# Reordering chunk 6's places, the powers and a key split at the end of layer 0's attention

**Trace summary.** One profiled execution on the slowest core, in us unless ns is written; L12 is line 12 of the kernel. 1 busy time (PEld: TensorE's weight loads), 2 busy tenths in 40 slices (PEclk: granted clock), 3 DMA queues, 4 the chain that ended last, 5 costly groups with the idle time before them and its releaser, 6 DMA issues.

```text
span 938.3 us, 20419 instructions
## 1 busy us (share of the span) xinstructions
PE 786.9 (84%) x6554; PEld 620.0 (66%) x6554; DVE 687.8 (73%) x1981; ACT 612.3 (65%) x2590; POOL 544.5 (58%) x786
## 2 busy tenths in 40 slices
PE   2698989888975499999678778789888889999997
PEld 1466666666653399998456556566666668888886
DVE  5688899987966434437499998898897685666665
ACT  2598889877842355435578888899996444444443
POOL 5256578887475301121556776865423867777775
PEclk9799999999976699999989999999999999999999
DMA  6998986477135642322554466256300000000000
GB/s 168 242 265 230 258 260 137 111 164 164 35 68 175 234 132 76 93 76 89 101 106 109 100 119 167 85 135 138 97 13 24 22 23 23 23 12 13 12 12 23
DMA packets 85138, 101.68 MB, mean 108 GB/s; under 512 B 8448, under 2 KB 70853, under 8 KB 84360
## 3 DMA queue, kind: packets, MB, share of 16 engines
q1 hardware_dynamic: 80936, 92.13, 38.4%
q0 software_dynamic: 4096, 8.25, 3.5%
HBM read 63.32 MB, written 45.99 MB: 117 GB/s over the span
## 4 chain that ended last, share of the span: by engine, by line
PE 40%; DVE 29%; ACT 11%; issue 10%; POOL 5%; DMA 2%; another core or an unknown queue 2%; SPq 0%; POOLq 0%; DVEq 0%; ACTq 0%
ACT exp L865 8%; DVE shift L1050 7%; PE psum L708 6%; PE psum L748 5%; PE psum L750 5%; PE psum L749 5%; DVE exp_T L1060 3%; DVE exp_T L1062 3%; DVE ln_stats L1032 2%; PE psum L591 2%; PE psum L578 2%; PE psum L696 2%; DVE inverse_spread L1073 2%; PE psum L697 2%
## 5 line engine op out<-in xcount | busy, mean ns | idle before, releaser
L865 ACT ACTIVATE exp<-psum,shift 128x120 f32<-128x120 f32 x1024 | 367.2, 443 | 76.6 <-DVE shift L1050 65.4
L865 ACT ACTIVATION_READ_ACCUMULATOR exp<-psum,shift 128x1 f32 x1024 | 275.9, 288 | 0.0
L578 PE MATMUL psum<-ident,exp 128*120 128x128 f32 x1024 | 162.8, 283 | 38.8 <-DVE exp_T L1062 20.8
L1050 DVE TENSOR_REDUCE shift<-psum 128x4 f32<-128x480 f32 x256 | 165.3, 647 | 32.6 <-PE psum L569 23.1
L1436 DVE SCALAR_TENSOR_TENSOR q_operand<-psum,comb,q_operand 128x256 f32<-128x256 f32 x256 | 111.5, 479 | 73.7 <-ACT q_operand L997 73.7
L1681 POOL TENSOR_TENSOR q_operand<-q_operand 128x512 f32<-128x512 f32 x95 | 125.3, 1319 | 57.8 <-DVE q_operand L1436 53.0
L578 PEld LDWEIGHTS psum<-ident,exp 128*120 128x120 f32 x1024 | 118.1, 141 | 59.2 <-DVE exp_T L1062 26.4
L997 ACT ACTIVATE q_operand<-psum 128x512 f32<-128x512 f32 x128 | 76.2, 599 | 114.7 <-PE psum L750 114.6
L1609 POOL DMA_INDIRECT got_rows<-scratch_y,slot_get x64 | 67.8, 1060 | 123.4 <-DMA scratch_y<-y_rows 106.4
L566 PE MATMUL psum<-neg_rows,const_bf 128*128 128x480 bf16 x256 | 98.4, 384 | 38.2 <-ACT exp L865 28.1
L569 PE MATMUL psum<-k_operand,q_operand 128*128 128x240 bf16 x512 | 97.6, 273 | 0.0
(11 more groups left out here) (177 smaller groups left out, 1668.6 us busy)
## 6 DMA issues: line engine op xcount, KB each, us to landing
k_operand<-scratch_k SPq DMA_DIRECT2D x32, 360.0 KB
q_operand<-scratch_q SPq DMA_DIRECT2D x30, 384.0 KB
scratch_q<-parts SPq DMA_DIRECT2D x15, 384.0 KB
scratch_k<-parts SPq DMA_DIRECT2D x14, 360.0 KB
scratch_xe<-in_zero_rows SPq DMA_DIRECT2D x8, 512.0 KB, 8.7
scratch_y<-in_zero_rows SPq DMA_DIRECT2D x8, 512.0 KB
scratch_q<-parts SPq DMA_DIRECT2D x15, 256.0 KB
scratch_k<-parts SPq DMA_DIRECT2D x14, 240.0 KB
```

What stands on the lines that cost most here:

```text
L578: ins = pe.transpose(ps[0:S2, T_BANKS[G % 2], u * S:(u + 1) * S], atts[l].expS[:, G % RING_E, u, :], ident[:, :])
L865: ins = act.activation(atts[l].expS[:, G % RING_E, u, :], ps[:, S_BANKS[G % 3], u * S2:(u + 1) * S2], ACT.Exp, bias=atts[l].shift[:, i % 2 ...
L1050: dve.tensor_reduce(atts[l].shift[:, i % 2, 4 * r:4 * r + 4], ps[:, S_BANKS[G % 3], 0:4 * S2].rearrange("p (h k) -> p h k", h=4), AX_X, AL ...
```

**Timings so far.**

- median of 3 runs: 940.13 us (939.58 to 942.54)
- profiled execution: 940.31 us, span 938.3 us, mean granted clock 0.949
- TensorE busy: 786.9 us (84%)
- VectorE busy: 687.8 us (73%)
- ScalarE busy: 612.3 us (65%)
- GpSimd busy: 544.5 us (58%)
- TensorE busy in 280 to 290, 290 to 300, 300 to 310, 310 to 320 us: 5.68, 4.83, 6.10, 0.00 us
- granted clock in the same four stretches: 0.66, 0.80, 0.67, 0.50

**Task.**

```python
x = x + tanh(g_xattn[0]) * L0_xattn(layernorm(x), ctx, ctx, fside, mask, ...)
x = x + tanh(g_ffn[0]) * L0_ffn(layernorm(x), ...)      # experts with a capacity
x = x + tanh(g_xattn[1]) * L1_xattn(layernorm(x), ctx, ctx, mask1, ...)
x = x + tanh(g_ffn[1]) * L1_ffn(layernorm(x), ...)

# L0_ffn: who goes where
probs = softmax(xf @ Wg); topv, topi = top_k(probs, 2)
oh = one_hot(topi.reshape(-1), e)
pos = sum(cumsum(oh, axis=0) * oh, axis=-1) - 1          # a running count over all tokens
keep = pos < cap
dest = where(keep, eidx * cap + pos, e * cap)
buf = zeros((e * cap + 1, d)).at[dest].set(xr)           # rows scattered to their experts
```

**Change tried.** Three edits in the order of the work; no operation is added or taken away.

- `start_slot`: the preparation of layer 1's second chunk (P = 9, of which layer 0 does the key alone) starts in slot 97 instead of 106, so its projection stands in slot 106 instead of 115, its split in slots 108 to 110 instead of 117 to 119, its stores in 111 to 115 instead of 120 to 124, and its fetch in 119 instead of 128.
- `NEXT0`, chunk 6 alone (behind slot 123): ranks in slot 135 instead of 134; taking the ranks, `positions` and `slots` in slot 140 instead of 136; sends from slot 141 instead of 140. Chunk 7's add stands in slot 138, its statistics in 139, its power in 140 and its root in 143.
- GpSimd's program: within a slot all powers come ahead of any chunk's `slots` and sends; before, they came in the order of the chunks. So chunk 6's power (slot 124) passes chunk 5's `slots` and chunk 4's last send.

```diff
--- before.py
+++ after.py
@@ -131,7 +131,7 @@
 
 def start_slot(l, P):
 
-    return ({1: 0, 2: 4} if l == 0 else {1: 0, 2: 0, 3: 0}).get(P, 16 * P - 38)
+    return ({1: 0, 2: 4, NCH + 1: 16 * NCH - 31} if l == 0 else {1: 0, 2: 0, 3: 0}).get(P, 16 * P - 38)
 
 
 
@@ -202,7 +202,7 @@
               ranks=15, take_ranks=17, positions=17, slots=17, send=18)
 
 NEXT0 = dict(stat=0, power=1, norm=4, turn=5, turned=6, gate=8, logits=10, top=10, one_hot=10, exp=11,
-             ranks=11, take_ranks=13, positions=13, slots=13, send=17)
+             ranks=12, take_ranks=17, positions=17, slots=17, send=18)
 TIGHT = dict(stat=0, power=1, norm=4, turn=7, turned=8, gate=11, logits=12, top=12, one_hot=13, exp=14,
              ranks=16, take_ranks=17, positions=17, slots=18, send=19, weigh=17, add_bo=20)
 
@@ -1645,9 +1645,10 @@
             if l == 0 and s % 16 == 2 and s // 16 + 1 < NCH:
                 masks(s // 16 + 1)
             for j in range(NCH):
+                if s - after_slot(j) == post_at(l, j)["power"]:
+                    powers(1, l * NCH + j)
+            for j in range(NCH):
                 o = s - after_slot(j)
-                if o == post_at(l, j)["power"]:
-                    powers(1, l * NCH + j)
                 if o == post_at(l, j)["norm"] and (l == 1 or j < ON_DVE):
                     normalise_rows(1, l * NCH + j, j)
                 if l == 0 and j < ON_DVE and o == post_at(l, j)["slots"]:
```

**Forecast.** One chain from chunk 7's residual add to its eight GpSimd sends was taken to set the end of layer 0's attention. Gain 0.2 less cost 0.3, plus a share of VectorE's stand, about 1 us off: 939.2 us (935.5 to 942.2).

**Outcome.** The edit cost 0.51% of the run time.

The change makes the kernel slower. In runs that alternate with the kernel before on one chip, the median is 946.87 us (943.88 to 948.75, 11 runs) against 941.94 us (939.58 to 943.34, 11 runs); the ratio is 1.0051, with a 95% interval of 1.0037 to 1.0064, or 4.8 us more. The profiled execution after has a span of 942.9 us against 938.3.

The account below looks back on a forecast made before the run.

Parts of the forecast that it names:

- the key's split: Early key's split in layer 0, moved nine slots sooner: the same work, about 0 us.
- The idle VectorE before 283.89 us: VectorE's 5.54 us stand while chunk 5's sends run: if tied to them, up to 1.3 us comes back.
- The late places: Chunk 6's places behind chunk 7's statistics: add 0.64 us sooner, spent by 2.19 us of places; about 0 us net.
- Chunk 6's eight sends: GpSimd loses chunk 6's early send at 290.62; one more send behind chunk 7's power costs 0.1 to 0.4 us.
- The other side: Slower case, 943 us: chunk 6's block holds back chunk 7's sends and the split collides; chance 0.13 slower by over 0.3%.
- a block of sends: In the slower case, chunk 6's eight sends, now one block, hold back chunk 7's sends; no separate size.
- a collision of the early split: In the slower case, the key's split collides with full engines nine slots sooner; no separate size.

**Why the prediction was wrong.**

The prediction gave 939.2 us (935.5 to 942.2) and 0.13 for slower by over 0.3%. Measured were 946.87 us against 941.94 for the kernel before, a ratio of 1.0051.

- **The failed step: the key's split was called the same work nine slots sooner, about 0.** It was priced as work that moves from one pair of slots to another, without asking what GpSimd had beside it in either place. This is the main cause of the loss. The change without the early split takes 1.0002 of the kernel before, with it 1.0051. With the whole change kept but GpSimd's three steps of the split (and the key's stores and fetch behind them) in their old slots, the kernel took 942.35 us against 941.74, a ratio of 1.0009, although the projection and the conversion stayed early. With the stores and the fetch alone put back it took 945.31 us against 940.25, a ratio of 1.0054. So it is GpSimd's three steps, 2.9 us of work, whose place costs some 4 us.
- **They cost in two ways.** In the slots that they left, they had kept chunk 4's sends apart. Without them seven sends follow each other (251.93 to 260.86 us), and VectorE, TensorE and ScalarE stand still inside that row, VectorE for 2.58 and 1.91 us. For the eight slots about it (exp_T of line 1060, once a slot, from number 112 to 120) VectorE needs 18.56 us instead of 17.14. With the whole change kept and each of those sends made to wait for the scores of the slot before its own, it needs 14.80 us, and the kernel takes 939.27 us against 940.25. In the slots that they came to, they run beside a small CAST on VectorE, which takes 1.83 us instead of 0.16 in the kernel with the powers and places moved but the split in its old slots; with the one-hot behind it that is 2.06 us. With the three steps back in their old slots the CAST takes 0.16 us again.
- **Why the parts don't add.** The early split alone costs 2.2 us, the late places 1.4 us, the powers first give 1.7 us: 1.9 us in all, against 4.8. The slot with the CAST is where two edits meet: between the exp_T ahead of it and the one behind it VectorE needs 2.63 us before and 2.75 with the early split alone, 1.96 with powers and places moved, but 4.01 with all three, since only with the powers first and the split early does VectorE come to the CAST just ahead of the key's steps. The prediction summed the edits one by one and had no such term.
- **The idle VectorE before 283.89 us was tied to the sends, as the prediction supposed, but the sign of the effect was wrong.** The prediction gave up to 1.3 us back, about 1 us in its sum, for chunk 5's sends ending 1.3 us sooner. With those sends held back behind the attention in the kernel before, the stand falls from 5.54 to 2.06 us. But the change moves the whole row of eight nearly as it is: counted from the same exp_T (number 124) it starts 0.55 us and ends 0.67 us sooner, and the stand grows to 6.48 us. The three slots with it (numbers 124 to 127) cost 0.93 us more, about 12.0 us in all kernels with the powers first and 11.1 or less in those without them while chunk 5's sends stand there. Why the order of powers lengthens it wasn't settled. One thing goes with it: chunk 4's last send, at 265.96 us before, now waits behind the power, and at 272.00 stands 3.81 us ahead of chunk 5's eight, where that distance was 7.80; no run moved it alone. The right reading of that row would have asked which other rows of sends the change makes or breaks.
- **The late places were read rightly, and mis-sized.** The add now starts as soon as the projection ends (291.47 and 2.05 us, then 293.55), and VectorE's places fill the wait for the power, so that the root starts 6.24 us behind the projection's start instead of 5.93: about no net gain, as predicted. Chunk 6's eight sends then reach chunk 7's, which was put at 0.1 to 0.4 us. Chunk 7's first send starts 17.82 us behind the projection's start in the full change and 17.85 in the kernel with the late places alone, against 17.15 before, so that term is 0.7 us. GpSimd's block starts 4.49 us behind the add instead of 3.73, as it now waits for the places (0.96 us) where it had waited for its own power.
- **The other side was named, and priced too low.** The prediction's way to a slower kernel was a block of sends and a collision of the early split, with 943 us. The collision was sought on full engines, though; it was on an engine that was far from full, GpSimd at 58%, and the block that cost most was chunk 4's, which the split's leaving made, not chunk 6's.
- **What isn't found.** The split adds 4.6 us to the other two edits by the ratios, and 3.6 us are found between exp_T 104 and 120, the 16 slots that hold the CAST and chunk 4's sends. The profiled executions also differ by 0.9 us ahead of the first exp_T (40.35 against 39.47 us), where no edit acts; that is taken as chance between executions and explains none of it.

The Trainium skill, "SBUF — State Buffer", section "Who interferes with whom", says that a cast of VectorE between SBUF tensors can take the port pair that it shares with GpSimd, and that then whoever issues first holds the pair for the whole instruction while the other is blocked. The trace agrees that one is blocked until the other ends: the CAST, 0.16 us where no step stands beside it, ends at 239.18 us, with GpSimd's step at 239.14, and with the early split alone at 238.36, the step at 238.34. It doesn't bear out who wins. In the full change the CAST starts at 237.35 us, 0.69 us ahead of the step, and is held all the same; a send of GpSimd was running then (236.90 to 238.01 us), but with such a send and no step behind it the CAST took 0.16 us (236.76 us, send 236.43 to 237.54).

**What to carry to other kernels.**

Work of an idle engine is also a spacer: before moving it away, see what it stood between, and what it will stand beside. Here three GpSimd steps kept indirect DMAs apart, and moving them made a row in which three other engines stood still. Where GpSimd issues indirect DMAs back to back under a pipeline, holding each to its slot with a wait is worth a trial: with the change kept it took the stretch of 18.56 us down to 14.80, below the 17.14 of the kernel before, on which it wasn't tried. And edits to the order of one engine's queue should be timed together, since they set which instructions meet.

**What the runs showed of the hardware.**

- Rows of back-to-back indirect DMAs of GpSimd go with stands of VectorE, TensorE and ScalarE at once, often with no named releaser. Eight sends from 273.76 to 284.06 us had a stand of 5.54 us; with them moved away, 2.06 us. It isn't so for each row: with chunk 4's sends paced, four from 253.64 to 258.61 us had no stand of VectorE over 0.4 us beside them.
- What is late in the stand of 5.54 us is a signal of TensorE. The transposes that VectorE waits for end at 279.78 us by their row, and the trace has their semaphore's update at 283.86, 4.08 us later; with the sends moved away it has it 0.01 us behind the end of their row. From 273 to 285 us the only DMA packets are those of the sends, so neither another transfer nor the loading of instructions lies there. What holds the signal, or the matmuls themselves, wasn't found (the end of a matmul in a row is modelled), and no run tells a port from a memory or a queue.
- Sends that stand apart don't show it: single ones at 250.84 and 256.15 us of the kernel before have no stand of VectorE over 0.7 us beside them.
- A CAST of VectorE of 0.16 us (128x8) is held until a GpSimd tensor step beside it ends: it took 1.83 us in the full change and 1.93 in two kernels made from it, and ended within 0.04 us of the step each time.
- A send's data may move long after the instruction ends on GpSimd. The send that ends at 238.01 us in the full change lands only at 243.05; in the kernel with the key's steps and DMAs put back, the same send ends at 237.54 and lands at 239.28. The tensor steps behind the send aren't what delays it: with the steps left behind it and the key's stores and fetch put back, its packets moved by 239.98 us, 1.2 us behind its end at 238.80, where in the full change they moved from 240.16 to 241.94. Which of the other transfers delays them wasn't settled. The Trainium skill, "Perfetto Trace Analysis", section "DMA Instruction — SWDGE (GPSIMD)", says that the profiler's end of such an instruction is the end of descriptor generation and not of the transfer; the trace agrees.
